# Last expert stage: logits and transposes in one pass, the shared expert's second layer ahead of the expert tiles, output rows scattered home

## The diff under test

In the last stage, each tile's logits and its turned rows come out of one pair of matmuls against a matrix made of the identity and the gate's weights (264 and 136 columns, the second adding to the first). A row now has 266 values: 128 of the token, 8 logits, 128 of the token, its own place in the token order and the code of its first expert. Rows that size are scattered to new scratch arrays (`xp`), which the first stage clears beside the old ones. The squares of the shared hidden values move from POOL to ACT. The shared expert's second layer with the residual (`base`) is computed for all 32 tiles before the first pair of expert tiles, and kept in on-chip memory. From a loaded row's last two values DVE works out where its result goes, and POOL scatters each pair's results straight to token order (`yp`), two indirect DMAs for a pair. The result rows then come back by plain loads on SP, tile by tile; wave 0 is combined and stored between the pairs from the 28th on, wave 1 after the last pair. The scatter of wave 1's tokens is issued partly before and partly between the pairs.

```diff
...
+
+    eye = np.eye(P, dtype=np.float32)
+    return np.concatenate([eye, gate[:, 0:E], np.zeros((P, P), np.float32), gate[:, E:2 * E], eye], 1)
...
+        self.xp = [nc.dram_tensor(f"xp{v}", (STILES * P, ROW), F32, kind="Internal").ap() for v in range(WAVES)]
+        self.yp = [nc.dram_tensor(f"yp{v}", (2 * SLOT + STILES * P, D), F32, kind="Internal").ap() for v in range(WAVES)]
...
-                sp.wait_ge(core.cleared, 16 * (WAVES * STILES // 4))
+                        sp.dma_start(core.xs[v][i * 4 * P:(i + 1) * 4 * P, :].rearrange("(p a) d -> p (a d)", p=P), zeros[:, 0:4 * D]).then_inc(core.cleared, 16)
+                        sp.dma_start(core.xp[v][i * 4 * P:(i + 1) * 4 * P, :].rearrange("(p a) d -> p (a d)", p=P), zeros).then_inc(core.cleared, 16)
+                sp.wait_ge(core.cleared, 2 * 16 * (WAVES * STILES // 4))
...
-                two = lambda a, u: a[u // HALF][u % HALF * 2 * P:(u % HALF + 1) * 2 * P, :].rearrange("(a p) d -> p a d", p=P)
-
                 def fetch(u):
-                    if u % HALF == 0:
-                        sp.wait_ge(scattered[u // HALF], SPUN + 2 * 16 * WTILES)
+                    v, q = divmod(u, HALF)
+                    if q == 0:
...
                     if u >= 4:
                         sp.wait_ge(*g["xturn"].done(0, u - 3))
-                    sp.dma_start(xin[u % 4], two(xs, u)).then_inc(xin_in[u % 4], 16)
-
-                def keep(u):
-                    sp.wait_ge(*g["yout"].done(0, u + 1))
-                    sp.dma_start(two(ys, u), yo[u % 4]).then_inc(y_stored[u % 4], 16)
+                        sp.wait_ge(*g["dest"].done(0, u - 3))
+                    sp.dma_start(xin[u % 4], xp[v][q * 2 * P:(q + 1) * 2 * P, :].rearrange("(a p) d -> p a d", p=P)).then_inc(xin_in[u % 4], 16)
+
+                def home(v, n):
+                    j = v * WTILES + n
+                    if n == 0:
+                        for q in range(4):
+                            sp.wait_ge(y_spread[q], FETCHED + 2 * 16 * (v + 1) * HALF // 4)
+                    if j >= AHEAD_HOME:
+                        sp.wait_ge(*g["comb"].done(0, j - AHEAD_HOME + 1))
+                    sp.dma_start(pair[:, n], back[v][n + 1]).then_inc(y_home[j % 4], 16)
+
+                def store(j):
+                    sp.wait_ge(*g["comb"].done(0, j + 1))
+                    sp.dma_start(rows[j], acc[j % 4]).then_inc(out_stored[j % 4], 16)
 
                 sp.wait_ge(*g["l1s"].done(0, GROUPS * KD))
                 for u in range(3):
                     fetch(u)
-                for u in range(TWO + 1):
+                for u in range(FIRST_STORE + WTILES):
                     if u + 3 < TWO:
                         fetch(u + 3)
-                    if u >= 1:
-                        keep(u - 1)
-                for j in range(NTOK):
-                    sp.wait_ge(*g["comb"].done(0, j + 1))
-                    sp.dma_start(rows[j], acc[j % 4]).then_inc(out_stored[j % 4], 16)
+                    if 0 <= u - FIRST_LOAD < WTILES:
+                        home(0, u - FIRST_LOAD)
+                    if 0 <= u - FIRST_STORE < WTILES:
+                        store(u - FIRST_STORE)
+                early = AHEAD_HOME
+                for n in range(early):
+                    home(1, n)
+                for n in range(WTILES):
+                    store(WTILES + n)
+                    if n + early < WTILES:
+                        home(1, n + early)
                 for s in out_stored:
                     sp.wait_ge(s, 16 * NTOK // 4)
 
...
-                def square(t):
-                    pool.wait_ge(*g["ups"].done(0, KD * (t + 1)))
-                    g["sqs"].mark(pool.tensor_tensor(hid0[t], hid0[t], hid0[t], ALU.mult), 0)
...
+                def scatter(v, n):
+                    j = v * WTILES + n
+                    if n == 0:
+                        pool.wait_ge(*g["pos"].done(0, v + 1))
+                    pool.wait_ge(*g["ytok"].done(0, j // 2 + 1))
+                    for c in range(2):
+                        pool.indirect_dma_start(xp[v][:, :], bass.IndirectOffsetOnAxis(ap=posu[v][:, c * WTILES + n:c * WTILES + n + 1], axis=0),
+                                                ytok[:, j, :], None).then_inc(scattered[v], 16)
+
+                def spread(u):
+                    pool.wait_ge(*g["dest"].done(0, u + 1))
+                    pool.wait_ge(*g["yout"].done(0, u + 1))
+                    for a in range(2):
+                        pool.indirect_dma_start(yp[u // HALF][:, :], bass.IndirectOffsetOnAxis(ap=dest[u % 8][:, a:a + 1], axis=0),
+                                                yo[u % 4][:, a, :], None).then_inc(y_spread[u % 4], 16)
+
                 for v in range(WAVES):
-                    gather(v)
+                    g["place"].mark(pool.tensor_copy(ytok[:, wave(v), ROW - 2], place), 0)
+                pool.wait_ge(*g["place"].done(0, WAVES))
+                for n in range(WTILES):
+                    scatter(0, n)
+                AHEAD_OF_TILES = 6
+                for n in range(AHEAD_OF_TILES):
+                    scatter(1, n)
+                for u in range(TWO):
+                    spread(u)
+                    if AHEAD_OF_TILES + u < WTILES:
+                        scatter(1, AHEAD_OF_TILES + u)
 
...
                 def yturn(b):
-                    if b >= 3:
-                        pe.wait_ge(*g["ytok"].done(0, b - 2))
+                    if b >= 2:
+                        pe.wait_ge(*g["ytok"].done(0, b - 1))
                     for a in range(2):
-                        for k in range(KD):
-                            ins = pe.transpose(core.bank(b % 3)[:, (2 * a + k) * P:(2 * a + k + 1) * P], Y[:, k, tok(2 * b + a)], eye)
...
+                def base(j):
+                    t, i = divmod(j, GT // P)
+                    dst = core.bank(j % 4)[:, 0:D]
+                    if i == 0:
+                        pe.wait_ge(*g["sqs"].done(0, KD * (t + 1)))
+                    if j >= 4:
+                        pe.wait_ge(*g["kept"].done(0, j - 3))
+                    for k in range(KD):
+                        pe.matmul(dst[:, k * P:(k + 1) * P], X4[:, k, tok(j)], eye, is_transpose=True, start=(k == 0), stop=False, skip_group_check=True)
+                    for k in range(KD):
+                        ins = pe.matmul(dst, hid0[t][:, k, i * P:(i + 1) * P], W2[:, k, 0, :], start=False, stop=(k == KD - 1), skip_group_check=True)
+                    ins.then_inc(g["base"].sem, 1)
+
+                for b in range(PAIRS):
                     yturn(b)
                 prefix(0)
-                logits(1)
-                for b in range(PAIRS // 2, PAIRS):
-                    yturn(b)
                 for t in range(GROUPS // 2):
                     shared(t)
                 prefix(1)
                 for t in range(GROUPS // 2, GROUPS):
                     shared(t)
                 pe.wait_ge(*g["ytok"].done(0, PAIRS))
-                pe.wait_ge(*g["ups"].done(0, GROUPS * KD))
+                for j in range(NTOK):
+                    base(j)
+                pe.wait_ge(*g["kept"].done(0, NTOK))
+                pe.wait_ge(*g["pos"].done(0, WAVES))
                 expert, opened = {}, {}
 
...
                 def ytoken(b):
...
                     act.wait_ge(*g["yturn"].done(0, b + 1))
-                    g["ytok"].mark(act.activation(ytok[:, 2 * b:2 * b + 2, :], core.bank(b % 3, 2, D), ACT.Copy), 0)
-
-                sigmoid(0)
-                for b in range(PAIRS):
-                    ytoken(b)
+                    g["ytok"].mark(act.activation(ytok[:, 2 * b:2 * b + 2, 0:2 * P + E], core.ps[:, 2 * (b % 2):2 * (b % 2) + 2, 0:2 * P + E], ACT.Copy), 0)
+
+                def sigmoid(v):
+                    act.wait_ge(*g["ytok"].done(0, (v + 1) * PAIRS // WAVES))
+                    g["sig"].mark(act.activation(sg[v], ytok[:, wave(v), P:P + E], ACT.Sigmoid), 0)
+
+                for v in range(WAVES):
+                    for b in range(v * PAIRS // WAVES, (v + 1) * PAIRS // WAVES):
+                        ytoken(b)
+                    sigmoid(v)
                 for q in range(GROUPS * KD):
-                    if q == 3:
-                        sigmoid(1)
                     act.wait_ge(*g["l1s"].done(0, q + 1))
-                    g["ups"].mark(act.activation(hid0[q // KD][:, q % KD, :], core.bank(3 + q % KD), ACT.Relu), 0)
+                    inner = hid0[q // KD][:, q % KD, :]
+                    g["ups"].mark(act.activation(inner, core.bank(4 + q % KD), ACT.Relu), 0)
+                    act.wait_ge(*g["ups"].done(0, q + 1))
+                    g["sqs"].mark(act.activation(inner, inner, ACT.Square), 0)
                 for i in range(TWO + 2):
...
+                    tt(tmp, one, bc(codes, 1, WTILES), ALU.mult)
+                    L(dve.tensor_reduce(ytok[:, wave(v), ROW - 1], tmp, AX.X, ALU.add))
...
+                def address(u):
+                    v, q = divmod(u, HALF)
```

(134 more changed lines are left out.)

58 lines of the change are left out of this document (16 added, 42 removed).

## What the kernel has to compute

```python
# x: (64, 64, 256) float32; g: output of the GRU stage before, same shape
logits = einsum('btd,ed->bte', g, gate_w)                 # 8 experts
_, idx = top_k(logits + lb_bias, 2)
w = sigmoid(take_along_axis(logits, idx, -1)); w = w / (sum(w) + 1e-6)
expert(e, t) = square(relu(t @ w1[e].T)) @ w2[e].T        # 256 -> 256 -> 256
moe    = sum over the two chosen experts of w * expert(e, g)
shared = square(relu(g @ cfc.T)) @ cproj.T
out    = x + moe + shared
```

## Baseline

| | before |
|---|---|
| time, median of 3 runs | 2604.57 us (2603.98 to 2607.87) |
| the profiled execution's own time, and its span | 2599.81 us, 2598.0 us |
| granted PE clock, mean of the profiled span | 0.95 of full speed |
| busy share of the span: PE, DVE, ACT, POOL | 87%, 54%, 40%, 38% |
| load of a pair, `sb<-xs`, issue to landing, median over the whole kernel | 3.9 us |
| store of a pair, `ys<-sb`, issue to landing, median over the whole kernel | 2.8 us |
| an indirect DMA on POOL, `sb<-ys,words`, busy | 984 ns each, 64 of them |
| combining one tile on DVE (two operations of the last stage) | 480 and 486 ns |
| one copy of a pair's result on DVE, `sb<-ps` 128x512 | 692 ns |
| DVE's square of a pair's hidden values, 128x512 | 797 ns |
| last stage alone | from 2282.55 us of the span to its end |

### Its profile

The page is one execution under the profiler, slowest core; times in us unless marked ns, Lnnn a source line. Parts: engine busy times, 40 slices in busy tenths (PEclk is TensorE's granted clock), DMA queues, the critical chain, the costliest instruction groups (busy, mean ns, idle before and its releaser), DMA issues. The chain is left out here.

```text
span 2598.0 us, 36475 instructions
## 1 busy us (share of the span) xinstructions
PE 2255.4 (87%) x11774; PEld 1507.6 (58%) x11774; DVE 1414.4 (54%) x3514; ACT 1043.9 (40%) x2545; POOL 977.7 (38%) x932
## 2 busy tenths in 40 slices
PE   6999989989972899984799887999998998997997
PEld 3555543336761566652466554556567777776876
DVE  3445478765255888885678826565512222242225
ACT  3333344432211566664455434455433333332330
POOL 3534533423664555552466621211100000038134
PEclk9999999999995999996799998999999999988998
DMA  5300000003783000001000001000101000014455
GB/s 196 125 0 0 0 1 0 0 0 132 254 285 98 1 1 0 0 0 62 17 17 17 1 19 33 17 17 25 37 1 74 0 0 0 0 49 154 132 165 150
DMA packets 85449, 135.02 MB, mean 52 GB/s; under 512 B 9170, under 2 KB 70867, under 8 KB 84179
## 3 DMA queue, kind: packets, MB, share of 16 engines
q1 hardware_dynamic: 73042, 99.99, 11.8%
q0 software_dynamic: 12288, 33.57, 4.1%
HBM read 76.77 MB, written 56.75 MB: 51 GB/s over the span
## 5 line engine op out<-in xcount | busy, mean ns | idle before, releaser
L2790 PEld LDWEIGHTS ps<-sb 128*128 128x128 f32 x1536 | 186.4, 191 | 54.6 <-DVE sb L2848 43.4
L2790 PE MATMUL ps<-sb 128*128 128x64 f32 x1536 | 191.8, 275 | 25.9 <-DVE sb L2848 24.1
L359 POOL TENSOR_TENSOR sb<-sb 128x512 f32<-128x512 f32 x128 | 129.0, 1043 | 164.1 <-ACT sb L631 141.8
L2762 POOL COPY sb<-sb 128x512 f32 x16 | 9.8, 610 | 360.9 <-DVE sb L2848 360.9
L1704 POOL TENSOR_TENSOR sb<-sb 128x512 f32<-128x512 f32 x128 | 129.5, 1043 | 6.8 <-ACT sb L1822 6.8
L2774 PE MATMUL ps<-sb 128*128 (+1 forms) x408 | 121.5, 404 | 2.4 <-PEq L2745 2.4
L2086 PE MATMUL ps<-sb 128*128 128x512 f32 x256 | 117.8, 615 | 6.1 <-DVE sb L2278 3.7
L2507 PE MATMUL ps<-sb 128*128 128x256 f32 x512 | 113.6, 381 | 6.2 <-ACT sb L2552 6.2
L2502 PE MATMUL ps<-sb 128*128 128x512 f32 x256 | 113.6, 598 | 4.8 <-ACT sb L2552 2.9
L2095 PE MATMUL ps<-sb 128*128 128x256 f32 x512 | 113.0, 382 | 0.8 <-ACT sb L2145 0.8
L2507 PEld LDWEIGHTS ps<-sb 128*128 128x128 f32 x512 | 96.2, 190 | 25.4 <-ACT sb L2552 12.8
(11 more groups left out here) (466 smaller groups left out, 5566.4 us busy)
## 6 DMA issues: line engine op xcount, KB each, us to landing
sb<-xs SPq DMA_DIRECT2D x80, 256.0 KB, 3.9
ys<-sb SPq DMA_DIRECT2D x80, 256.0 KB, 2.8
xs<-sb SPq DMA_DIRECT2D x20, 512.0 KB, 15.1
sb<-gates SPq DMA_DIRECT2D x32, 256.0 KB, 4.8
sb<-w_exp SPq DMA_DIRECT2D x1, 4616.0 KB, 15.1
sb<-x SPq DMA_DIRECT2D x8, 512.0 KB, 3.9
xr<-sb SPq DMA_DIRECT2D x32, 128.0 KB, 2.9
sb<-xr SPq DMA_DIRECT2D x8, 512.0 KB, 4.5
```

Source lines behind the costliest of these rows:

```text
L359: ins = pool.tensor_tensor(self.kb[j % 2][:, m, b, :, :], bc(keys(m, b), 1, HH), bc(const(self.core, "head"), 2, NS), ALU.mult)
L2790: ins = pe.matmul(gate(i, n)[:, m, :], W[n][:, KD + k, m * P:(m + 1) * P], x[:, k, :], start=False, stop=(k == KD - 1), skip_group_check=True)
```

## Expected

The last stage was taken as mostly PE-bound, with DMA waits at the pair loop's start and at the end. Head +23, pairs -16 and end -13 sum to -6 us, giving 2598 us, range 2585 to 2612.

## On the chip

Change in run time: -0.86%.

The changed kernel takes 2583.53 us, median of 4 runs (2580.94 to 2584.67), against 2605.07 us for the kernel before in the same comparison: a ratio of 0.9914, 95% interval 0.9897 to 0.9931, or about 22 us less. The prediction said 2598 us with a range of 2585 to 2612. The direction holds, the size is more than three times the forecast one, and the time lies just under the range.

What follows compares the result with a forecast made beforehand.

Steps and rivals of the forecast that it cites:

- the length of the end: Last stage's end: 39.5 us after the change, against 52.6 us from the first base matmul to the end before.
- End: End of the last stage: copy, scatters and landing 6, load 4, sixteen tiles 24, store and close 5; 13 us less.
- The close: Very end of the kernel: last store and close together take 5 us.
- Head: Stage start to first pair: 68.7 us becomes about 92 with combined tiles, shared layers, prefixes and waits; 23 us more.
- a slow clock at first: Start of the head: 32 combined tiles at about 0.72 us take some 27 us, including an initially slow PE clock.
- Pairs: Loop of 40 pairs: 194.1 us against PE's 174, loads queued on SP behind result waits; about 16 us go.
- 4 us of waits: Pair loop: only about 16 of the 20 us above PE's own 174 us go.
- The way to slower: Pair loop: POOL's indirect DMAs and DVE's longer chain keep 194 us, giving 2614 us; slower by over 0.2%: chance 0.20.

## Looking back

### Why the prediction was right on the direction and too small on the size

The change touches three parts of the last stage. The head runs from the stage's start to the first pair of expert tiles, the pair loop holds the 40 pairs, and the end runs from the last pair's result to the end of the kernel. The kernel became about 22 us faster because the pair loop lost 19.9 us of stalls and the end lost 19.7, while the work moved ahead of the pairs added only 18.4. The prediction had named all three, as +23, -16 and -13 us, and was too cautious in each: 4.6 + 3.9 + 6.7 = 15.2 us, which is the whole distance from its -6 to the stage's -21.2. The step that failed most is the length of the end, put at 39.5 us and measured at 33.1.

- **End, predicted -13, measured -19.7.** The forecast added up four parts. The last copy, the scatters and their landing were put at 6 us and took 6.5; the first load was put at 4 and took 2.6; sixteen tiles were put at 24, or 1.5 each, and took 21.7, or 1.36 each; the last store and close were put at 5 and took 2.2. The close is the largest miss: the old kernel's had taken 5.3 us, with POOL issuing indirect DMAs up to the end, and the new one's is shorter for a reason that no run shows. The mechanism was right. Plain loads, four at a time, took the place of POOL's indirect DMAs, and with the second wave's rows brought back by POOL again the end was 22.3 us longer, 16.8 of them through the pace of the tiles, and the kernel was as slow as before the change, ratio 0.9999 (0.9986 to 1.0011). What the rest of the rewrite gave the end was not measured apart: before, 17 us of it were second-layer matmuls for wave 0, with the gathers for wave 1 behind them. With the plain loads the DMA engines are 80% busy from 2552 to 2577 us and move 246 GB/s.

- **Head, predicted +23, measured +18.4.** It was taken that logits and turned rows, in their combined pass of 264 and 136 columns, would need 27 us: 32 tiles at 0.72, which is 23, and some 4 us for "a slow clock at first". The pass took 21.9 us, 0.68 a tile, at a granted clock of 1.00. The slow clock did not come with the stage's start: with the pass split again into 8-column matmuls and transposes the clock was 0.61 there and the head grew by 12.2 us. The rest of this term was right: the shared first layer with its prefix sums took 29.5 us, and the 32 tiles of the shared second layer 35.0 us, as forecast. That the layer costs its PE time there was shown by moving half of it, 17.3 us of matmuls, behind the pairs again. The head became 12.9 us shorter, until the scatter of the first wave ended it, and the end stayed as it was. That kernel took 2572.39 us, the lowest time of all, with a last stage 11.4 us shorter in the trace than the changed kernel's. So moving the second half of the layer ahead as well cost about 11 us of the gain.

- **Pairs, predicted -16, measured -19.9.** PE needs 4.33 us for a pair, and the loop now takes 174.0 us, what the forecast gave for PE's work alone; it had added 4 us of waits that did not come. It put all stalls down to SP, which loaded a later pair only after waiting for an earlier pair's result, and that is only the larger part of the cause. Storing each result one pair later in the old kernel, the only edit, took 12.0 us off the loop. The old kernel with the squares of the shared hidden values on ACT in place of POOL, and nothing else changed, had a loop 6.4 us shorter: at the first pair POOL's squares had held one DVE operation for 4.89 us, which takes 0.69 alone. The prediction did not look at what that move removes. Both edits together took 17.4 us off the loop and made the old kernel 0.64% faster (0.43 to 0.85%). So SP's order gives 12 us and not 16, and that the term came out near 19.9 is in part luck. Of the remaining 2.5 us, 2.3 lie at the first pair's matmuls: with both edits they still follow an 8.4 us wait of PE for the first load and run at a granted clock of 0.50, in the changed kernel they follow the second layer and run at 1.00. No run tests that alone.

- **The way to slower** was that POOL's indirect DMAs and DVE's longer chain would hold the pairs at 194 us. They did not: DVE was busy 83.6 us of the 170.9 us and POOL 92.6, and PE did not wait for either after the first pair.

The range of 2585 to 2612 us missed the measured 2583.53 by little, and not by one large error: the three terms were all rounded to the cautious side (a slow clock, four microseconds of waits, 1.5 us a tile and 5 for the close), and such reserves add up like the terms do.

### What to carry to other kernels

In a queue that both fetches ahead and stores results, look at what stands in front of each fetch: here a one-pair shift of the store, with not a byte changed, took 12 us off the pair loop and made the kernel 9 to 10 us faster, nearly half of what the rewrite of the stage gave, and with the squares moved off POOL as well it was two thirds or a little more. Where a gather ends a kernel, see whether the producer can scatter to the final order in the shade of other work, so that the exposed part is plain loads. Work moved ahead of a loop is paid in full only if the loop could have started earlier; move just as much as fills the wait that stands there anyway. Here half of the layer left 4.4 us of that wait and still made the last stage 11.4 us shorter than the whole layer did. And when work moves from one engine to another, look at what it had been holding up: POOL's squares stand nowhere in the chain of waits, but a DVE operation that stands in it took 4.89 us beside them.

### What the runs showed of the hardware

- Under matmuls with 8 columns the granted clock fell although PE was busy in the records. It was 1.00 before them, 0.76 in their first 5.5 us and 0.50, the 1.2 GHz level, in the 5.8 us behind those, with PE busy 5.80 of 5.80 us. The wide matmuls in the same place ran at 1.00, the 2.4 GHz level. The Trainium skill's page "TensorE: Matmul & The Clock Gate" ("What's actually happening") says that the clock follows how busy PE has been; the busy share of the profile does not show that difference.

- A DVE operation with two operands in on-chip memory (SBUF) waited until POOL's whole row of eight squares was over, and not only the one that ran: 4.89 us against 0.69 with no squares on POOL. The kernel before with each result stored one pair later shows it again, with 4.99 us.

- Where POOL issued indirect DMAs up to the end, 5.0 to 5.4 us passed from the last combination to the end of the span (the four forms of the kernel before, and the changed one with POOL's gathers); where POOL had been done for 25 us or so, it was 2.2 us (the three other forms of the changed kernel). A store of 128 KB ended all of them. The runs show the difference and not its cause.
